# Four graph layers on one core: two dense passes merged, a score column dropped, one stage's order of work rewritten

## The chip, the cores and the metric

The kernel runs on one core of a Trainium2 chip. The metric is device microseconds of that core for one execution: 6005.5 us as the median of three runs (5999.24 to 6007.97). The engines are named as the profile names them: PE (TensorE matrix products), PEld (its weight loads), DVE (VectorE), ACT (ScalarE), POOL (GpSimd), SP (SyncE, which issues most DMAs).

## The reference, cut to what matters

Four layers on a graph of 100,000 nodes (64 features) and 50,000 edges sorted by destination, each followed by a residual sum and a layer norm over the features:

```python
x = _layernorm(x + _L0_gnn_ref(...))   # two GCN convolutions, 64 -> 128 -> 64, relu between
x = _layernorm(x + _L1_gnn_ref(...))   # attention over the edges of a destination
x = _layernorm(x + _L2_gnn_ref(...))   # attention with 10 relation types, edge features, two leaky outputs
x = _layernorm(x + _L3_gnn_ref(...))   # message MLP on edges, update MLP on nodes
# in _L1_gnn_ref:
z = feature @ W_out + b_out
s_src = z @ attn_w[:d]; s_dst = z @ attn_w[d:]
e = gelu(s_src[src] + s_dst[dst])                  # softmax of e over the edges of each destination
h = segment_sum(a[:, None] * z[src], dst) + (feature @ res_W + res_b)
```

Most nodes have no incoming edge at all. For those every layer is a dense function of the node's own row; only nodes that are the destination of an edge need gathers, scans and a softmax.

## The kernel before, in words

The kernel therefore has two kinds of work. **Dense passes** (class Nodes, from L791) run over all nodes in 98 blocks of 1024: 128 partitions of 8 rows. **Slot passes** run over the edges in 98 blocks of 512 (4 tiles of 128): rows are gathered by POOL with indirect DMAs (four a block), transposed by PE, scanned along the edges by DVE (a running sum that flags reset at each new destination) and projected by PE.

The stages follow one another, with all engines waiting for each other between them:

- preparation: indices, degrees, constants (weights centred, so that the layer norm needs no mean).
- own_phase (L1020): the GCN layer for nodes without edges, beside a gather of the destinations' own rows. PE transposes a block (L874), projects to 128 features (L885), convolves back to 64 (L897) and sums with bias and residual (L918, L922); ACT copies, applies relu and squares; DVE reduces the squares, inverts, scales (L1016) into `n_res`. SP stores it to `x1_table`. Beside it go `node_table` (for gathers by source) and `h_table`.
- node_attention_phase (L1139): the attention layer for nodes without edges, for which only the residual part is left. It loads the block from `x1_table` (L842), transposes it, adds one product with `res_pair` (L932) to a bias (L928), normalizes, and stores to `x2_table`.
- first_conv_phase, second_conv_phase: the edge part of the GCN layer, in both directions along the slots, each with another dense pass riding along (relations, update).
- attention_phase (L1907): the edge part of the attention layer. Softmax steps run on chunks of 14 blocks.
- relation_phase (L2093): the edge part of the relation layer, in chunks of 7 blocks; message_phase: the last layer.

A row of `x1_table` is 65 wide: 64 features and, as column 64, the score `s_src` of the node, made by widened weights (`cen2`, `w2_cen`, `b2_wide`, `cen_pair`, all 65 wide). In attention_phase ACT copies this column out of the gathered rows (keep_score, L2030).

The order of the work is written out by hand. `over_turns` takes pairs of a step and a lag and, for each turn, calls every step on block (turn - lag); an engine's instructions then run in just that order:

```python
def over_turns(*stages):
    for turn in range(max(lag + blocks for _, lag, blocks in stages)):
        for stage, lag, blocks in stages:
            if 0 <= turn - lag < blocks:
                stage(turn - lag)
```

Semaphores tie the engines together: each step waits for its inputs and for its output buffer to be read (`res` has four halves, `rows` six in the dense passes). In relation_phase a block passes twice: once upward (turn, scan, join, mask, project, match: its score) and, X = 15 blocks later, downward with its softmax share (weigh, scan, mix, write, leak, add_up: its output). The steps of the chunk's softmax, `soft.after(lag, step, engine)`, are called once in 7 turns. ACT moves halves of the scan between the partitions into `r_flipped` (L2300, L2307), which `mix` on DVE (L2391, L2393) adds and multiplies; `pair_up` is L2382, `leak` L2399, the mask L2367, the projection L2239 and L2241.

## Time and profile before

| | us |
|---|---|
| median of the runs | 6005.5 |
| the profiled execution, whole | 5996.79 |
| its span | 5994.6 |
| PE busy | 5185.0 (86%), granted clock 0.83 |
| DVE busy | 3270.7 (55%) |
| ACT busy | 1938.4 (32%) |
| POOL busy | 2647.9 (44%) |

| stage | from us | to us |
|---|---|---|
| preparation | 0 | 273 |
| own_phase | 273 | 800 |
| node_attention_phase | 800 | 1230 |
| first_conv_phase | 1230 | 1816 |
| second_conv_phase | 1816 | 2610 |
| attention_phase | 2610 | 3367 |
| relation_phase | 3367 | 4961 |
| message_phase | 4961 | 5994 |

Times are from the start of the span; the stage borders are read from the first and last instructions of the stages' tiles. Busy time of PE is modelled: products are pipelined, and the duration of a row is longer than the distance from its start to the next one's. A row of the timeline merges equal instructions that follow one another (x16: sixteen of them). A 32-bit product counts as two instructions.

### The profile page before, as it was taken

How to read it: one execution, taken by the hardware profiler on the slowest of the kernel's cores; microseconds unless marked ns; L12 is line 12 of the kernel's file. 1: busy time of each engine (PE TensorE's matmuls, PEld its weight loads, DVE VectorE, ACT ScalarE, POOL GpSimd, SP SyncE). 2: the span in 40 equal slices, each digit the busy share in tenths (PEclk: the TensorE clock that was granted, in tenths of full speed). 3: DMA queues.
4: the chain of work that ended last, by engine and by line, in shares of the span. 5: the costliest groups of instructions: out<-in, count | busy, mean ns of one | idle time of the engine just before them, and what ended most of it. 6: DMA issues, size and time to landing. Idle time of an engine off the chain costs nothing. (4 is left out here: it accounts for less than half of the span.)

```text
span 5994.6 us, 80279 instructions
## 1 busy us (share of the span) xinstructions
PE 5185.0 (86%) x25439; PEld 3292.0 (55%) x25439; DVE 3270.7 (55%) x6745; ACT 1938.4 (32%) x3629; POOL 2647.9 (44%) x2761
## 2 busy tenths in 40 slices
PE   6899966689998999957998888889888887888887
PEld 1277754467776777734666544445454454444444
DVE  9855533356664555545455576766766753333332
ACT  0055533334443333311211124444434332222222
POOL 0177710056654444457551322222222106777777
PEclk9899976689998999977555698878888857878888
DMA  1199954478984555544442333333333213222221
GB/s 32 39 280 288 289 152 122 123 178 216 223 213 125 140 138 132 137 89 108 93 104 61 82 90 79 80 73 80 80 72 80 60 28 73 61 62 61 71 61 31
DMA packets 1226440, 675.62 MB, mean 113 GB/s; under 512 B 1009462, under 2 KB 1042509, under 8 KB 1226024
## 3 DMA queue, kind: packets, MB, share of 16 engines
q1 hardware_dynamic: 1138216, 582.13, 36.4%
q0 software_dynamic: 87808, 88.36, 8.1%
q8 instruction: 210, 3.44, 0.2%
q14 instruction: 206, 1.69, 0.1%
HBM read 410.58 MB, written 262.23 MB: 112 GB/s over the span
## 5 line engine op out<-in xcount | busy, mean ns | idle before, releaser
L2147 POOL DMA_INDIRECT r_got<-x_table,slot_idx x392 | 378.8, 966 | 1151.4 <-DVE r_rows L2340 874.7
L1003 DVE TENSOR_REDUCE n_power<-n_square 128x8 f32<-128x512 f32 x392 | 268.9, 686 | 858.3 <-ACT n_square L978 858.3
L1315 POOL DMA_INDIRECT a_got<-node_table,src_idx x392 | 370.6, 945 | 641.0 <-POOLq L1141 455.4
L1496 POOL DMA_INDIRECT b_rows<-h_table,slot_idx x392 | 369.7, 943 | 420.0 <-PE b_rows_t L1539 295.8
L1039 POOL DMA_INDIRECT o_rows<-in_x_dram,dst_idx x392 | 378.9, 967 | 385.9 <-POOLq L346 266.2
L2455 POOL DMA_INDIRECT m_rows<-x_table,slot_idx x392 | 376.6, 961 | 363.0 <-POOLq L2137 243.8
L2239 PE MATMUL r_source_t<-r_masked,rel_pair 64*128 64x512 f32 x980 | 486.4, 643 | 0.0
L2241 PE MATMUL r_own_t<-r_masked,rel_pair 64*128 64x512 f32 x980 | 486.2, 643 | 0.0
L1938 POOL DMA_INDIRECT t_got<-x_table,slot_idx x392 | 376.4, 960 | 237.2 <-issue 107.8
L2463 POOL DMA_INDIRECT out_dram<-s_res,put_out x392 | 390.1, 995 | 139.2 <-issue 110.1
L978 ACT ACTIVATE n_square<-n_sum_t 128x512 f32<-128x512 f32 x392 | 234.0, 597 | 635.0 <-PE n_sum_t L944 278.9
L2590 DVE TENSOR_TENSOR_SCAN m_both<-m_keep,m_both,m_rows_t 128x512 f32<-128x512 bf16 x97 | 124.2, 1280 | 559.0 <-PE m_rows_t L2517 559.0
L1213 ACT ACTIVATE s_square<-s_sum_t 128x256 f32<-128x256 f32 x392 | 148.9, 380 | 751.9 <-PE s_sum_t L2012 417.3
L1219 DVE TENSOR_REDUCE s_power<-s_square 128x4 f32<-128x256 f32 x392 | 162.9, 416 | 293.3 <-ACT s_square L1213 293.3
L874 PE MATMUL n_turned_t<-ident,n_rows 128*128 128x128 f32 x1568 | 279.2, 308 | 48.4 <-DMA n_rows<-x_table 34.8
L2239 PEld LDWEIGHTS r_source_t<-r_masked,rel_pair 64*128 64x128 f32 x980 | 194.9, 209 | 224.5 <-issue 195.2
L2367 DVE SCALAR_TENSOR_TENSOR r_masked<-r_half,r_both_t 128x512 f32<-128x512 bf16 x490 | 301.2, 682 | 10.1 <-PE r_both_t L2224 10.0
L1016 DVE TENSOR_TENSOR n_res<-n_sum_t,n_scale 128x512 f32<-128x512 f32 (+1 forms) x392 | 271.8, 693 | 14.1 <-DVE n_scale L1009 0.7
L874 PEld LDWEIGHTS n_turned_t<-ident,n_rows 128*128 128x128 f32 x1568 | 210.0, 159 | 126.3 <-issue 76.5
L952 ACT ACTIVATE n_turned_s<-n_turned_t 128x512 f32<-128x512 f32 x392 | 230.4, 588 | 98.7 <-PE n_turned_t L874 98.5
L2289 ACT ACTIVATE r_scan<-r_both_t 128x512 f32<-128x512 f32 (+1 forms) x113 | 67.3, 595 | 533.8 <-DVE r_both_t L2358 533.8
L2010 PE MATMUL s_sum_t<-w_out_cen,t_scan 128*128 128x64 f32 x784 | 232.5, 396 | 0.0
(386 smaller groups left out, 12328.8 us busy)
## 6 DMA issues: line engine op xcount, KB each, us to landing
n_rows<-x_table SPq DMA_DIRECT2D x294, 256.0 KB, 3.4
x_table<-n_res SPq DMA_DIRECT2D x196, 256.0 KB
node_table<-n_wide SPq DMA_DIRECT2D x98, 272.0 KB, 3.7
x_table<-n_res SPq DMA_DIRECT2D x98, 260.0 KB
h_table<-n_conv SPq DMA_DIRECT2D x98, 256.0 KB
x_table<-s_res SPq DMA_DIRECT2D x196, 128.0 KB
r_feats<-in_edge_attr_dram SPq DMA_DIRECT2D x390, 64.0 KB
n_rows<-in_x_dram SPq DMA_DIRECT2D x97, 256.0 KB, 3.6
```

Source lines behind the costliest of these rows:

```text
L874: last = nc.tensor.transpose(self.turned_t[:, q * P:(q + 1) * P], self.rows[:, n % AHEAD, 2 * q:2 * q + 2, :].rearrange("p j d -> p (j d)" ...
L1016: nc.vector.tensor_tensor(self.res[:, n % 4].rearrange("p (g j) d -> p g j d", g=2), self.sums(n), self.scale[:, n % 2].rearrange("p (g j) ...
L1039: nc.gpsimd.indirect_dma_start(out=rows[:, n % 4, t, :], out_offset=None, in_=x, in_offset=bass.IndirectOffsetOnAxis(ap=dst_idx[:, n * TIL ...
L1315: nc.gpsimd.indirect_dma_start(out=got[:, n % 4, t, :], out_offset=None, in_=node_table, in_offset=bass.IndirectOffsetOnAxis(ap=src_idx[:, ...
L1496: nc.gpsimd.indirect_dma_start(out=rows[:, n % 4, t, 0:D], out_offset=None, in_=h_table, in_offset=bass.IndirectOffsetOnAxis(ap=slot_idx[: ...
L1938: nc.gpsimd.indirect_dma_start(out=got[:, n % RING, t, :], out_offset=None, in_=x1_table, in_offset=bass.IndirectOffsetOnAxis(ap=slot_idx[ ...
L2147: nc.gpsimd.indirect_dma_start(out=got[:, n % RING, t, :], out_offset=None, in_=x2_table, in_offset=bass.IndirectOffsetOnAxis(ap=slot_idx[ ...
L2239: nc.tensor.matmul(source_t[:, :], rel_pair[0:D, k, :], masked[0:D, n % 2, k, :], start=(k == 0), stop=(k == PAIRS - 1), skip_group_check= ...
L2241: last = nc.tensor.matmul(own_t[:, :], rel_pair[D:P, k, :], masked[D:P, n % 2, k, :], start=False, stop=(k == PAIRS - 1), skip_group_check ...
L2367: nc.vector.scalar_tensor_tensor(out=masked[:, n % 2, k, :], in0=half[:, n % 3, :], scalar=float(k), in1=both_t[:, :], op0=ALU.is_equal, o ...
L2455: nc.gpsimd.indirect_dma_start(out=rows[:, n % 4, t, 0:D], out_offset=None, in_=x3_table, in_offset=bass.IndirectOffsetOnAxis(ap=slot_idx[ ...
L2463: nc.gpsimd.indirect_dma_start(out=out, out_offset=bass.IndirectOffsetOnAxis(ap=put_out[:, n * TILES + t:n * TILES + t + 1], axis=0), in_= ...
```

## The change

1. The dense attention pass moves into own_phase. A second Nodes object, `fed`, takes its rows from the first one's `n_res` in SBUF instead of loading `x1_table`, four to five turns behind it. node_attention_phase is gone.
2. `x1_table` is 64 wide; the widened weights, biases and sums lose the column, so that the sum of a GCN block fits one PSUM bank instead of two and takes one bias product instead of two. The score is made in attention_phase by DVE: a product of the gathered rows with `source_row` and a sum over the features.
3. In relation_phase the steps on PE and DVE have another order, and `r_flipped` has two halves.
4. In the gathers of own_phase and of both convolutions, the third and fourth transfers of a block wait until the dense pass has finished an earlier block.

```diff
-W1 = D + 1
+FED_LAG = 4
-    x1_table = dram("x1_table", (SLOTS + PADDED, W1))
+    x1_table = dram("x1_table", (SLOTS + PADDED, D))
...
     class Nodes:
-        def __init__(self, c, layer):
+        def __init__(self, c, layer, fed_by=None):
...
-            self.sum_t = [pb(c, f"n_sum_t{h}", [P, 2, 512] if gcn else [P, 512]) for h in range(2)]
+            self.sum_t = [pb(c, f"{tag}_sum_t{h}", [P, 512]) for h in range(2)]
...
         def turn(self, pe, n):
+            else:
+                pe.wait_ge(self.fed_by.ready[n], self.fed_by.ready.done(n))
+                if n >= 1:
+                    pe.wait_ge(self.copied[n - 1], self.copied.done(n - 1))
             for q in range(ROWS // 2):
+                else:
+                    pair = self.fed_by.res[:, n % 4, 2 * q:2 * q + 2, :].rearrange("p j d -> p (j d)")
...
         def sum_up(self, pe, n):
             if self.gcn:
-                for g in range(2):
-                    nc.tensor.matmul(to[:, g, 0:4 * W1], ones3[:, :], b2_wide[:, :, :].rearrange("k j d -> k (j d)"),
-                                     start=False, stop=False, skip_group_check=True)
...
+                nc.tensor.matmul(to[:, :], ones3[:, :], b2_wide[:, :, :].rearrange("k j d -> k (j d)"), start=False, stop=False,
+                                 skip_group_check=True)
+                for q in range(ROWS // 2):
+                    last = nc.tensor.matmul(to[:, pair(q)], rows_s[:, pair(q)], cen_pair[:, :, :].rearrange("k j d -> k (j d)"),
+                                            start=False, stop=True, skip_group_check=True)
...
         def scale_rows(self, dve, n):
+            if self.fed is not None and n >= 4:
+                dve.wait_ge(self.fed.turned[n - 4], self.fed.turned.done(n - 4))
...
     def own_phase():
             nodes = Nodes(c, "gcn")
+            fed = Nodes(c, "attention", nodes)
...
                         for t in range(TILES):
+                            if t == TILES // 2 and n >= 5:
+                                pool.wait_ge(nodes.ready[n - 5], nodes.ready.done(n - 5))
...
-                    over_turns((store, AHEAD + 4, BLOCKS), (store_own, AHEAD + 1, BLOCKS), (load, 0, BLOCKS), (store_table, 3, BLOCKS))
+                    over_turns((store_fed, AHEAD + FED_LAG + 2, BLOCKS), (store, AHEAD + 4, BLOCKS), (store_own, AHEAD + 1, BLOCKS), (load, 0, BLOCKS),
+                               (store_table, 3, BLOCKS))
...
-                    over_turns((sum_up, 3, BLOCKS), (convolve, 2, BLOCKS), (project, 1, BLOCKS), (turn, 0, BLOCKS))
+                    over_turns((sum_up, 3, BLOCKS), (convolve, 2, BLOCKS), (project, 1, BLOCKS), (turn, 0, BLOCKS),
+                               (sum_fed, FED_LAG + 1, BLOCKS), (turn_fed, FED_LAG, BLOCKS))
...
-                    over_turns((squares, 3, BLOCKS), (roots, 3, BLOCKS), (bend, 1, BLOCKS), (copy, 0, BLOCKS), (widen, 0, BLOCKS))
+                    over_turns((squares, 3, BLOCKS), (roots, 3, BLOCKS), (bend, 1, BLOCKS), (copy, 0, BLOCKS), (widen, 0, BLOCKS),
+                               (squares_fed, FED_LAG + 1, BLOCKS), (copy_fed, FED_LAG, BLOCKS), (roots_fed, FED_LAG + 1, BLOCKS))
...
-                               (scale_own, 1, BLOCKS), (set_numbers, 0, BLOCKS))
+                               (scale_own, 1, BLOCKS), (set_numbers, 0, BLOCKS),
+                               (powers_fed, FED_LAG + 1, BLOCKS), (invert_fed, FED_LAG + 1, BLOCKS), (scale_fed, FED_LAG + 1, BLOCKS))
-    def node_attention_phase():
...
     def attention_phase():
+                    def match_source(n):
+                        dve.wait_ge(gathered[n], gathered.done(n))
+                        if n >= 2:
+                            dve.wait_ge(score_kept[n - 2], score_kept.done(n - 2))
+                        nc.vector.tensor_tensor(matched[:, n % 2], got[:, n % RING],
+                                                source_row[:, :].unsqueeze(1).to_broadcast([P, TILES, D]), ALU.mult).then_inc(source_matched[n], 1)
+
+                    def keep_score(n):
+                        dve.wait_ge(source_matched[n], source_matched.done(n))
...
+                        nc.vector.tensor_reduce(source_score[:, (n // CHUNK) % 2, :, n % CHUNK], matched[:, n % 2], AX_X,
+                                                ALU.add).then_inc(score_kept[n], 1)
...
-                    over_turns((invert, X + 3, BLOCKS), (weigh, X, BLOCKS), (sum_up, 1, BLOCKS + X), (mask, X + 3, BLOCKS),
-                               (scale, X + 3, BLOCKS), (powers, X + 2, BLOCKS),
+                    over_turns((invert, X + 3, BLOCKS), (weigh, X, BLOCKS), (sum_up, 1, BLOCKS + X), (match_source, 1, BLOCKS), (mask, X + 3, BLOCKS),
+                               (scale, X + 3, BLOCKS), (powers, X + 2, BLOCKS), (keep_score, 1, BLOCKS),
...
     def relation_phase():
-            flipped = sb(c, "r_flipped", [P, EDGE_BLOCK])
+            flipped = sb(c, "r_flipped", [P, 2, EDGE_BLOCK])
...
-                    over_turns((turn, 1, BLOCKS + X), soft.after(6, soft.turn_ends, pe), soft.after(8, soft.turn_sums, pe), soft.after(9, turn_shares, pe),
-                               (write, X + 3, BLOCKS), (match, 4, BLOCKS), (add_up, X + 4, BLOCKS), (join, 1, BLOCKS),
-                               soft.after(6, soft.turn_peaks, pe), soft.after(8, soft.turn_totals, pe), (project, 2, BLOCKS))
+                    over_turns((turn, 1, BLOCKS + X), (write, X + 3, BLOCKS), (match, 4, BLOCKS), (join, 1, BLOCKS),
+                               soft.after(6, soft.turn_ends, pe), soft.after(8, soft.turn_sums, pe), soft.after(9, turn_shares, pe),
+                               (add_up, X + 4, BLOCKS), soft.after(6, soft.turn_peaks, pe), soft.after(8, soft.turn_totals, pe),
+                               (project, 2, BLOCKS))
...
-                        if m >= 1:
-                            act.wait_ge(mixed_made[m - 1], mixed_made.done(m - 1))
-                        nc.scalar.activation(flipped[D:P, :], scan[0:D, (m + X) % SCANS, :], ACT.Copy).then_inc(moved_made[m], 1)
+                        if m >= 2:
+                            act.wait_ge(mixed_made[m - 2], mixed_made.done(m - 2))
+                        nc.scalar.activation(flipped[D:P, m % 2, :], scan[0:D, (m + X) % SCANS, :], ACT.Copy).then_inc(moved_made[m], 1)
...
-                    over_turns((sum_up, 1, BLOCKS + X), (pick_out, 3, BLOCKS), soft.after(6, soft.run_peaks, dve), soft.after(8, soft.copy_fades, dve),
-                               soft.after(8, soft.run_totals, dve), soft.after(9, keep_shares, dve), (pair_up, 3, BLOCKS), (mix, X + 2, BLOCKS),
-                               (leak, X + 3, BLOCKS), (weigh, X, BLOCKS), (mask, 1, BLOCKS), (powers, X + 4, BLOCKS),
+                    over_turns((sum_up, 1, BLOCKS + X), (pick_out, 3, BLOCKS), (mix, X + 2, BLOCKS),
+                               soft.after(6, soft.run_peaks, dve), soft.after(8, soft.copy_fades, dve),
+                               soft.after(8, soft.run_totals, dve), soft.after(9, keep_shares, dve), (weigh, X, BLOCKS), (mask, 1, BLOCKS),
+                               (powers, X + 4, BLOCKS), (pair_up, 3, BLOCKS), (leak, X + 3, BLOCKS),
```

The gathers of the two convolutions get the same lines as own_phase's, waiting for block n - 5 in the first and n - 4 in the second.

## Rows read from the trace of the kernel before

**Rows 1.** Windows: stretch, length, busy us by engine (instructions), clock, DMA share, GB/s
```profile
core 0: us, PE busy (x) PEld busy (x) DVE busy (x) ACT busy (x) POOL busy (x), PEclk, DMA share, GB/s
273.00:800.00 527.00, 513.45 (x3332) 375.03 (x3332) 289.09 (x687) 295.99 (x490) 378.93 (x392) 0.96 0.91 273
300.00:740.00 440.00, 440.00 (x2920) 322.26 (x2919) 253.22 (x602) 258.65 (x429) 334.06 (x347) 0.99 0.95 286
800.00:1230.00 430.00, 269.10 (x1274) 202.55 (x1274) 156.88 (x295) 135.42 (x294) 1.86 (x2) 0.69 0.45 120
2900.00:2926.00 26.00, 26.00 (x91) 17.04 (x91) 16.63 (x31) 3.12 (x12) 13.24 (x15) 0.50 0.51 113
...
4052.00:4161.00 109.00, 97.14 (x407) 53.43 (x407) 75.09 (x134) 44.26 (x67) 27.12 (x28) 0.83 0.33 77
```

**Rows 2.** Timeline of PE in own_phase: start us, us, line, operation, operands, count
```profile
499.91 0.28 PE L918 MATMUL n_sum_t<-b_wide,ones 3*128 3x260 bf16 x1
...
501.52 1.90 PE L897 MATMUL n_sum_t<-w_cen,n_hidden 128*128 128x65 f32 x16
503.35 1.13 PE L885 MATMUL n_hidden_t<-n_turned_s,w 64*128 64x512 f32 x4
504.41 0.66 PE L874 MATMUL n_turned_t<-ident,n_rows 128*128 128x128 f32 x4
505.00 0.28 PE L918 MATMUL n_sum_t<-b_wide,ones 3*128 3x260 bf16 x1
```

**Rows 3.** Timeline of PE in first_conv_phase, one block's dense and edge products
```profile
1505.96 0.38 PE L936 MATMUL n_sum_t<-slope_pair,n_turned_s 128*128 128x128 f32 x2
...
1507.74 1.00 PE L1385 MATMUL a_conv_t<-w_cen,a_hidden 128*128 128x64 f32 x8
1508.59 1.08 PE L888 MATMUL n_hidden_t<-n_turned_s,fc_pair 128*128 128x512 f32 x2
...
1510.47 0.39 PE L1376 MATMUL a_hidden_t<-a_root,split 9*128 9x512 bf16 x1
1510.78 0.70 PE L1378 MATMUL a_hidden_t<-a_scan,w 128*128 128x512 f32 x1
```

**Rows 4.** Timeline of PE in relation_phase, before the downward half starts
```profile
3444.02 0.66 PE L2217 MATMUL r_rows_t<-ident,r_rows 128*128 128x128 f32 x4
...
3446.78 0.60 PE L2224 MATMUL r_both_t<-ident,r_got 128*64 128x128 f32 x4 [1.16 <-ACT r_scan L2289]
...
3452.96 0.66 PE L2217 MATMUL r_rows_t<-ident,r_rows 128*128 128x128 f32 x4
```

**Rows 5.** Timeline of PE in relation_phase, both halves running: add_up and join
```profile
4053.74 0.43 PE L2271 MATMUL s_sum_t<-cen,r_leaky 128*128 128x64 f32 x2
...
4056.64 0.63 PE L2224 MATMUL r_both_t<-ident,r_got 128*64 128x128 f32 x4
```

**Rows 6.** Timeline of DVE in relation_phase, a turn without softmax steps
```profile
4052.03 1.29 DVE L2358 TENSOR_TENSOR_SCAN r_both_t<-r_keep,r_scan,r_rows_t 128x512 f32<-128x512 f32 x1 [2.80 <-PE r_rows_t L2217]
...
4055.89 0.69 DVE L2382 TENSOR_TENSOR r_pair<-r_picked,r_bent 128x512 f32<-128x512 f32 x1 [1.99 <-ACT r_bent L2295]
...
4059.78 0.69 DVE L2399 SCALAR_TENSOR_TENSOR r_leaky<-r_plain 128x512 f32<-128x512 f32 x1 [1.89 <-ACT r_plain L2313]
4060.39 0.42 DVE L2340 TENSOR_TENSOR r_rows<-r_got,f_own_share 128x256 f32<-128x256 f32 x1
...
4065.25 1.28 DVE L2358 TENSOR_TENSOR_SCAN r_both_t<-r_keep,r_scan,r_rows_t 128x512 f32<-128x512 f32 x1
```

**Rows 7.** Timeline of DVE in relation_phase, softmax steps of a chunk, first and last
```profile
4104.30 0.14 DVE L1778 COPY f_peak<-f_small_t 7x1 f32<-7x1 f32 x1
...
4107.77 0.16 DVE L1240 RECIPROCAL s_scale<-s_deviation 128x4 f32<-128x4 f32 x1
...
4137.11 0.14 DVE L1857 COPY f_small<-f_small_t 7x1 f32<-7x1 f32 x1
...
4144.18 1.27 DVE L2358 TENSOR_TENSOR_SCAN r_both_t<-r_keep,r_scan,r_rows_t 128x512 f32<-128x512 f32 x1
```

**Rows 8.** Waits in attention_phase, 2650 to 2730 us: total us, times, longest
```profile
ACT t_source_score L2030 <- DMA t_got<-x_table,slot_idx: 76.1, 17, 5.6
```

More of the change, by code:

```diff
@@ L897, in convolve @@
                     last = nc.tensor.matmul(self.sums(n)[:, q // 2, 2 * (q % 2) + odd, :], self.hidden[:, n % 2, odd, q * P:(q + 1) * P],
-                                            w2_cen[:, :], start=(q % 2 == 0 and odd == 0), stop=True, skip_group_check=True)
+                                            w2_cen[:, :], start=(q == 0 and odd == 0), stop=True, skip_group_check=True)
             last.then_inc(self.convolved[n], 1)
@@ L916, in sum_up @@
             if self.gcn:
-                for g in range(2):
-                    nc.tensor.matmul(to[:, g, 0:4 * W1], ones3[:, :], b2_wide[:, :, :].rearrange("k j d -> k (j d)"),
-                                     start=False, stop=False, skip_group_check=True)
-                    for q in (2 * g, 2 * g + 1):
-                        at = 2 * (q - 2 * g)
-                        last = nc.tensor.matmul(to[:, g, at * W1:(at + 2) * W1], rows_s[:, pair(q)],
-                                                cen_pair[:, :, :].rearrange("k j d -> k (j d)"), start=False, stop=True,
-                                                skip_group_check=True)
+                nc.tensor.matmul(to[:, :], ones3[:, :], b2_wide[:, :, :].rearrange("k j d -> k (j d)"), start=False, stop=False,
[3 more added lines that the diff above has]
+                                            start=False, stop=True, skip_group_check=True)
             else:
@@ L1314, in gather @@
                         for t in range(TILES):
+                            if t == TILES // 2 and n >= 5:
+                                pool.wait_ge(nodes.ready[n - 5], nodes.ready.done(n - 5))
                             nc.gpsimd.indirect_dma_start(
@@ L1494, in gather @@
                         for t in range(TILES):
+                            if t == TILES // 2 and n >= 4:
+                                pool.wait_ge(nodes.ready[n - 4], nodes.ready.done(n - 4))
                             col = block_of(n) * TILES + t
@@ L1549, in add_up @@
                             k = slice(t * P, (t + 1) * P)
-                            nc.tensor.matmul(to[:, t, :], root[:, (n // GROUP) % 2, place_of(block_of(n))][:, k], split9[:, V_B2:V_B2 + W1], start=(t == 0), stop=False,
+                            nc.tensor.matmul(to[:, t, :], root[:, (n // GROUP) % 2, place_of(block_of(n))][:, k], split9[:, V_B2:V_B2 + D], start=(t == 0), stop=False,
                                              skip_group_check=True)
@@ L1915, in attention_phase @@
             norm = SlotNorm(c)
-            got = sb(c, "t_got", [P, RING, TILES, W1])
+            got = sb(c, "t_got", [P, RING, TILES, D])
+            matched = sb(c, "t_matched", [P, 2, TILES, D])
             source_score = sb(c, "t_source_score", [P, 2, TILES, CHUNK])
@@ L2615, in build @@
     until_tabled.close()
-    node_attention_phase()
     first_conv_phase()
```

165 lines of the change are left out of this document (71 added, 94 removed).

## The prediction

> **What bounds the kernel now.** I read the stages first. The windows by stage show two dense passes over all nodes one after the other: the dense GCN stage (own_phase), 527 us, with TensorE (PE) busy 513 us at a granted clock of 0.96, and the dense attention stage (node_attention_phase), 430 us, with PE busy 269 us at 0.69 [rows 1]. In the middle of the first, PE is busy 440.00 of 440.00 us while the DMA engines are busy 0.95 of the time at 286 GB/s [rows 1]. The timeline of PE inside it shows one node block every 505.00 - 499.91 = 5.09 us, each group starting when the one before it ends [rows 2]. The second stage takes 430/98 = 4.39 us for a block in which every engine is mostly idle: a short chain, repeated. Then the relation stage: one softmax chunk (7 blocks) takes 109 us, of which PE is busy 97, at a clock of 0.83, and VectorE (DVE) 75, so neither is full and waits between them set the pace [rows 1]. DVE's timeline names the waits: in a block without softmax steps, 13.22 us from scan to scan, it stands 1.99 us ahead of r_pair (for ScalarE's tanh) and 1.89 us ahead of r_leaky (for ScalarE's r_plain), with the mask that PE's next projection needs still behind them [rows 6]. Of the granted clock, 1.0 stands for 2.4 GHz and 0.5 for 1.2 GHz.
>
> **The merged stage.** Removed: 430 us of stage, its 98 loads of x1 (256 KB each) and one stage change. Added to every GCN block, on PE: a bias product of 512 columns, eight products of 128 columns, four transposes. The relations' dense pass in the first convolution has the same forms at full clock: sixteen products take 1507.74 - 1505.96 = 1.78 us, so eight take 0.89; a 512-column bias 1510.78 - 1510.47 = 0.31 [rows 3]. Four transposes take 505.00 - 504.41 = 0.59 [rows 2]. Together 1.79 us. Saved on PE without the score column: the GCN sum falls from 501.52 - 499.91 = 1.61 us (two biases, eight 130-column products, [rows 2]) to 0.31 + 0.89 = 1.20, less 0.41; the convolve, sixteen products of 65 columns in 503.35 - 501.52 = 1.83 us [rows 2], goes to twice 1508.59 - 1507.74 = 0.85 us (eight of 64, [rows 3]), less 0.13. A block is then 5.09 + 1.79 - 0.41 - 0.13 = 6.34 us. Ramp and drain of the stage now are 527 - 98 x 5.09 = 28 us; the two further turns of the fed chain drain in about 2 x 4.39 = 9. So 98 x 6.34 + 28 + 9 = 658 us in place of 957: **299 us less**.
>
> What lies beside PE has room: ScalarE is busy 296/98 = 3.0 us a block and gets 135/98 = 1.4 more; DVE 289/98 = 2.9 and 157/98 = 1.6 more; POOL 379/98 = 3.9 [rows 1], all under 6.34. Two waits are added. DVE's scaling of block n waits until the fed transposes of block n-4 have read the same buffer; queued behind it on DVE are copy_conv, scale_own and the fed steps, but that read is three turns old by then. PE's fed transpose of a block waits for DVE's scaling of it, a turn earlier; if late, it holds the next block's sum. SP issues one store more and one load less, at lag 12, past none of the loads. DMA bounds the block from the other side: engine time now is 0.95 x 5.09 = 4.84 us a block, and the added store costs between 0 and all of the 0.45 x 4.39 = 1.98 us that load and store together cost in the removed stage [rows 1]: at most 6.82 us a block, 47 us more than forecast. I take PE's 6.34, as the store is of long rows, unlike the load.
>
> **Relation order.** With mix moved up, pair_up and leak moved behind the mask, and two halves of r_flipped, the waits of 1.99 and 1.89 us fall away; DVE's work is 13.22 - 3.88 = 9.34 us a turn [rows 6]. PE is late next. Its new turn: transposes, write, match, then join, which waits for scan and copy of the same turn. Before the second half of the pipeline starts, PE already runs so: join starts 3446.78 - 3444.02 = 2.76 us after the turn's start, 1.16 of it idle behind one 512-column product [rows 4]; the second one (write, of the same shape) fills most of that idle time, so join stays at 2.76. From join to the next turn are 3452.96 - 3446.78 = 6.18 us [rows 4], and add_up comes between, 4056.64 - 4053.74 = 2.90 [rows 5]: 11.84 us against 13.22. A chunk would be 7 x 11.84 = 82.9 us. But DVE's softmax steps still come in lumps: 4107.77 - 4104.30 = 3.47 us in one turn and 4144.18 - 4137.11 = 7.07 in another [rows 7], over a slack of 11.84 - 9.34 = 2.5 us: 1.0 and 4.6 us of PE idle, and I add 0.4 for the turn in between, where sum_rows waits for ScalarE's exponentials: 6 us. The longest stop will cost clock: between 0 and a whole turn at half rate (11.84 - 2.76 = 9 us); I take 4, about the middle, as the chunk's clock is between its levels now too, 0.83 [rows 1]. A chunk: 93 us, 16 less than 109. Both halves of the pipeline run together for about 80 of the 98 turns, 11.4 chunks: **182 us less**. Ends: 298 us (all seven turns at 11.84) and 63 (only the four turns without a long step gain 1.38 each).
>
> **Attention, edges.** The source score becomes two DVE instructions of 128x256 a block. The nearest row, such an operation on gathered rows (r_rows, 0.42 us [rows 6]), prices them at 0.84 us, 82 us of DVE work. In the steady part PE is busy 26.00 of 26.00 us at a clock of 0.50 while DVE is busy 16.6 [rows 1], so most is covered; where DVE does a chunk's softmax it is not, about 0.84 x 7 chunks = 6 us. The waiting moves too: ScalarE stood 76.1 of 80 us behind gathers at the start of the stage, which cost nothing there [rows 8]; DVE has scans and softmax queued behind that wait. The first chunk needed those gathers anyway, so I charge one share-out that no longer runs beside a gather, 7 us (ends 0 and 76). **13 us more.** What clock this stage is granted may change by itself, either way; that is in the range, not in the sum.
>
> The second convolution loses a 65th column on 8 instructions a block; at (1.83 - 1.70)/16 = 0.008 us each that is **6 us less** (0 to 12). Splitting a gather's four transfers in pairs I cost at nothing: its data are used about three turns later, and POOL needs 3.9 us of a block; without that cover one pair late would cost up to two transfers, 2 x 0.97 us a block [rows 1]. In the preparation six small instructions go and one comes: nothing.
>
> Sum against the profiled execution (5996.8 us): -299 - 182 + 13 - 6 = -474, so 5523; the median of the runs is 8.7 higher than that execution, so **5532 us**.
>
> **Rivals.** *Softmax turns keep their length.* The long turns may be set by the chain through the 1x7 rows on PE, DVE and ScalarE rather than by DVE's queue. For: the moved steps are still one after another. Against: DVE is busy 75 of 109. Only 63 us come back: 5651. Chance 0.15.
>
> *DMA sets the merged block.* For: 0.95 busy now. Against: PE has no gap. 6.82 us a block: 5579. Chance 0.10.
>
> *All relation turns at PE's pace.* DVE runs ahead and hides its lumps: 298 us instead of 182: 5416. Chance 0.09.
>
> *A busy PE that is not full.* PE's weight loads cover 322 of 440 us [rows 1], 322/86 = 3.75 us for each of the stretch's 86 blocks; if they were the real limit, the merged block would need no more than 3.75 + 1.79 = 5.54 us, 78 us less: 5454. Against it stands that each group starts at the end of the one before [rows 2]. Chance 0.05. The Trainium skill (Trainium Kernel Development and Optimization, Performance Expectations) says that matmul busy time is a bad measure of nearness to the limit and weight-load share a good one; by that rule this rival would be the forecast, and the start times of the trace speak against it.
>
> *The fed chain does not overlap* and its 4.39 us are added to the 5.09: 9.48 us a block, 98 x 3.14 = 308 more: 5840. It would take one late wait in each turn; none is in sight. Chance 0.05.
>
> *Slower: the merged stage at half clock.* Place: PE in own_phase. The attention stage shows a PE with no gap that still gets 0.50 [rows 1]. If the fed waits drop the merged stage to that level and it stays there, a block is 12.68 us, the stage 1280 instead of 957: 5532 + 622 = 6154. Each block at half clock costs 6.34 us, so it decides from (5994 - 5532)/6.34 = 73 of the 98 blocks on. Against: the stage holds 0.99 in its middle [rows 1] with such work. Chance 0.04. The Trainium skill (TensorE: Matmul & The Clock Gate, What's actually happening) has it that half rate is the default and activity releases it; by that alone this rival has no chance, but the 26 busy microseconds at 0.50 do not agree with it.
>
> **The numbers.** The forecast (5532, by itself 5460 to 5610) has 0.52; the others 0.48 as given. The range 5410 to 5680 takes in the first four rivals. A measurement here tells no change within 0.2%, 12 us. Faster: all but the half clock and a rest of the fed chain, 0.95; same 0.01; slower 0.04.
>
> **What would show it.** Right: PE with no gap and a block every 6.3 us in the merged stage, clock near 1; DVE no longer idle ahead of r_pair and r_leaky; light relation turns of 11.8 us, with one long PE stop ahead of r_both_t in every chunk; t_matched behind a wait for t_got at the start of attention only. Wrong: a merged block near 7 us with DMA waits, or at 0.5 clock; relation chunks above 103 us; an attention stage more than 40 us longer.

## The result, and the profile after

The changed kernel takes 5522.7 us (median of 8 runs, 5507.35 to 5531.3), against 5998.2 us for the kernel before beside it (8 runs, 5990.78 to 6007.97): a ratio of 0.9205, 95% interval 0.9193 to 0.9216. The forecast was 5532 us, range 5410 to 5680.

The page of the changed kernel: span, then busy time, share and instructions by engine.

```profile
span 5519.3 us, 80161 instructions
PE 4955.5 (90%) x25341; PEld 3150.8 (57%) x25341; DVE 3320.1 (60%) x6936; ACT 1920.6 (35%) x3531; POOL 2658.2 (48%) x2761
```

Its stages as windows (columns as in [rows 1]): merged own_phase, first convolution, second convolution, attention, relation; between the first two, the middle of the merged stage.

```profile
273.00:941.00 668.00, 656.06 (x4508) 495.40 (x4508) 434.02 (x981) 421.70 (x784) 370.24 (x392) 0.98 0.84 254
300.00:880.00 580.00, 580.00 (x4029) 438.92 (x4029) 386.37 (x874) 375.29 (x700) 337.09 (x358) 1.00 0.87 261
941.00:1530.00 589.00, 572.49 (x3626) 433.12 (x3626) 379.66 (x785) 263.69 (x490) 370.12 (x392) 0.98 0.85 211
1530.00:2328.00 798.00, 761.51 (x4802) 570.54 (x4802) 388.39 (x882) 287.11 (x589) 369.68 (x392) 0.92 0.49 131
2328.00:3057.00 729.00, 597.69 (x2508) 393.31 (x2508) 462.89 (x958) 114.31 (x251) 377.50 (x392) 0.63 0.38 90
3057.00:4484.00 1427.00, 1317.80 (x5744) 744.43 (x5744) 1069.09 (x1894) 592.60 (x923) 397.04 (x392) 0.85 0.35 82
```

What the reader is to see: in the middle of the merged stage PE is busy 580.00 of 580.00 us at clock 1.00. Set against the stages of before, each from the first instruction of the stage to the first of the next one; so measured, the stages of before start at 273.1, 798.5, 1227.8, 1816.0, 2612.7, 3367.5 and 4961.4 us, up to 2.7 us from the rounded borders that the forecast used:

| stage | before | after | measured | forecast |
|---|---|---|---|---|
| own_phase + node_attention, merged | 954.7 | 667.9 | -287 | -299 |
| first_conv | 588.2 | 588.4 | 0 | 0 |
| second_conv | 796.7 | 798.1 | +1 | -6 |
| attention | 754.8 | 729.3 | -26 | +13 |
| relation | 1593.8 | 1427.8 | -166 | -182 |
| message | 1033.3 | 1034.6 | +1 | 0 |
| whole | 5994.6 | 5519.3 | -475 | -474 |

The sum agrees far better than its terms: the misses of +12, 0, +7, -39, +16 and +1 us cancel but for a few. So the experiments ask about the terms.

One block of the merged stage, timeline of PE in the changed kernel (columns as in [rows 2]):

```profile
502.76 0.38 PE L932 MATMUL s_sum_t<-res_wide,ones 3*128 3x512 bf16 x1
503.08 1.16 PE L936 MATMUL s_sum_t<-res_pair,s_turned_s 128*128 128x128 f32 x8
504.07 0.60 PE L881 MATMUL s_turned_t<-ident,n_res 128*128 128x128 f32 x4
504.60 0.39 PE L924 MATMUL n_sum_t<-b_wide,ones 3*128 3x512 bf16 x1
504.92 1.16 PE L927 MATMUL n_sum_t<-cen_pair,n_turned_s 128*128 128x128 f32 x8
505.91 1.90 PE L904 MATMUL n_sum_t<-w_cen,n_hidden 128*128 128x64 f32 x16
507.74 1.13 PE L892 MATMUL n_hidden_t<-n_turned_s,w 64*128 64x512 f32 x4
508.80 0.66 PE L881 MATMUL n_turned_t<-ident,n_rows 128*128 128x128 f32 x4
509.39 0.38 PE L932 MATMUL s_sum_t<-res_wide,ones 3*128 3x512 bf16 x1
```

Each group starts when the one before it ends; the fed work stands between the loaded block's transposes and its sum, without a gap. A block is 509.39 - 502.76 = 6.63 us.

A turn of the relation stage, timeline of DVE (answers [rows 6]):

```profile
3636.64 1.29 DVE L2358 TENSOR_TENSOR_SCAN r_both_t<-r_keep,r_scan,r_rows_t 128x512 f32<-128x512 f32 x1 [1.07 <-PE r_rows_t L2216]
...
3639.13 0.69 DVE L2393 TENSOR_TENSOR r_mixed<-r_flipped,r_scan 64x512 f32<-64x512 f32 x1
...
3643.50 0.69 DVE L2382 TENSOR_TENSOR r_pair<-r_picked,r_bent 128x512 f32<-128x512 f32 x1
3644.10 0.69 DVE L2399 SCALAR_TENSOR_TENSOR r_leaky<-r_plain 128x512 f32<-128x512 f32 x1
```

No wait is left ahead of r_pair and r_leaky, where 1.99 and 1.89 us stood; the wait that is left is for PE's next transposes, ahead of the scan. But in a light turn those two waits had not held up PE: the turn of before in which they stand ran on PE without a stop (timeline of PE, before):

```profile
4051.34 0.66 PE L2217 MATMUL r_rows_t<-ident,r_rows 128*128 128x128 f32 x4
...
4062.59 0.66 PE L2217 MATMUL r_rows_t<-ident,r_rows 128*128 128x128 f32 x4
```

That is 11.25 us at full clock. What PE of before did wait for, in the two chunks from 4030.65 to 4248.92 us, was DVE's softmax rows (waits: total, times, longest; three more sum to 3.2 us):

```profile
PE f_small_t L1828 <- DVE f_total L1821: 8.9, 2, 4.5
PE f_small_t L1753 <- DVE f_peak L1743: 5.9, 2, 3.0
PE f_small_t L1894 <- DVE f_share L1875: 5.6, 2, 3.0
```

In the changed kernel, PE over a light turn, from one turn's transposes to the next:

```profile
3706.91 0.66 PE L2216 MATMUL r_rows_t<-ident,r_rows 128*128 128x128 f32 x4
...
3708.36 1.02 PE L2249 MATMUL f_score_t<-r_pair,ones_cols 128*7 128x512 f32 x2
3709.67 0.60 PE L2223 MATMUL r_both_t<-ident,r_got 128*64 128x128 f32 x4 [0.29 <-ACT r_scan L2289]
3710.10 0.33 PE L2270 MATMUL s_sum_t<-cen,r_leaky 128*128 128x64 f32 x2
3710.37 0.43 PE L2271 MATMUL s_sum_t<-cen,r_scan 64*128 64x64 f32 x2
...
3712.91 1.16 PE L2232 MATMUL r_own_t<-ident,r_feats 128*128 128x128 f32 x8
...
3718.49 0.66 PE L2216 MATMUL r_rows_t<-ident,r_rows 128*128 128x128 f32 x4
```

Join starts 2.76 us after the turn's start, as [rows 4] had it, and a light turn at full clock is 11.58 us. But the average of a chunk's seven turns is 95.4/7 = 13.6 us, in the window of one chunk:

```profile
3619.90:3715.30 95.40, 90.84 (x404) 51.46 (x402) 72.67 (x131) 44.40 (x67) 27.42 (x28) 0.87 0.36 87
```

and the waits of PE there (two chunks; total, times, longest) don't explain the difference:

```profile
PE r_both_t L2223 <- ACT r_scan L2289: 7.9, 14, 2.8
```

That is 4.0 us a chunk, of which 7 x 0.29 = 2.0 belong to the light turn already. The rest is the granted clock, 0.87: turns that take 11.6 us at full clock take 13.2 where the clock falls to half for some microseconds in them, and in most turns it does.

### The profile page after: what moved, and what is told of

It is laid out like the page before. It is cut to its first block and busy times, and to the rows that moved or that the text cites. A ratio compares the mean times of both kernels' runs of the same rounds, so it can differ in the third digit from the quotient of the medians.

```text
span 5519.3 us, 80161 instructions
## 1 busy us (share of the span) xinstructions
PE 4955.5 (90%) x25341; PEld 3150.8 (57%) x25341; DVE 3320.1 (60%) x6936; ACT 1920.6 (35%) x3531; POOL 2658.2 (48%) x2761
## 5 line engine op out<-in xcount | busy, mean ns | idle before, releaser
L2146 POOL DMA_INDIRECT r_got<-x_table,slot_idx x392 | 397.0, 1013 | 978.4 <-DVE r_rows L2340 713.2
L2238 PE MATMUL r_source_t<-r_masked,rel_pair 64*128 64x512 f32 x980 | 525.8, 687 | 0.0
L2240 PE MATMUL r_own_t<-r_masked,rel_pair 64*128 64x512 f32 x980 | 525.6, 687 | 0.0
L1007 DVE TENSOR_REDUCE n_power<-n_square 128x8 f32<-128x512 f32 x294 | 200.6, 682 | 454.7 <-ACT n_square L982 454.7
L2238 PEld LDWEIGHTS r_source_t<-r_masked,rel_pair 64*128 64x128 f32 x980 | 209.6, 224 | 249.6 <-issue 235.8
L982 ACT ACTIVATE n_square<-n_sum_t 128x512 f32<-128x512 f32 x294 | 175.7, 598 | 409.8 <-PE n_sum_t L948 275.0
L2367 DVE SCALAR_TENSOR_TENSOR r_masked<-r_half,r_both_t 128x512 f32<-128x512 bf16 x490 | 300.9, 678 | 11.4 <-PE r_both_t L2223 11.4
L2358 DVE TENSOR_TENSOR_SCAN r_both_t<-r_keep,r_scan,r_rows_t 128x512 f32<-128x512 f32 (+1 forms) x112 | 143.9, 1285 | 235.1 <-PE r_rows_t L2216 234.8
L881 PE MATMUL n_turned_t<-ident,n_rows 128*128 128x128 f32 x1176 | 196.3, 293 | 40.5 <-DMA n_rows<-x_table 26.8
L948 PE MATMUL n_sum_t<-u_w_cen,n_hidden 128*128 128x64 f32 x1568 | 221.4, 264 | 0.0
L2005 PE MATMUL s_sum_t<-res_pair,t_scan 128*128 128x64 f32 x784 | 213.6, 368 | 0.0
```

The lines of the kernel that those rows point to most:

```text
L948: last = nc.tensor.matmul(to[:, q * P + odd * D:q * P + odd * D + D], hidden[:, odd, pair(q)], u_w2_cen[:, :], start=False, stop=True, ski ...
L2146: nc.gpsimd.indirect_dma_start(out=got[:, n % RING, t, :], out_offset=None, in_=x2_table, in_offset=bass.IndirectOffsetOnAxis(ap=slot_idx[ ...
L2238: nc.tensor.matmul(source_t[:, :], rel_pair[0:D, k, :], masked[0:D, n % 2, k, :], start=(k == 0), stop=(k == PAIRS - 1), skip_group_check= ...
L2240: last = nc.tensor.matmul(own_t[:, :], rel_pair[D:P, k, :], masked[D:P, n % 2, k, :], start=False, stop=(k == PAIRS - 1), skip_group_check ...
L2367: nc.vector.scalar_tensor_tensor(out=masked[:, n % 2, k, :], in0=half[:, n % 3, :], scalar=float(k), in1=both_t[:, :], op0=ALU.is_equal, o ...
```

## The experiments

Stage times are taken as in the table above. Each kernel is the changed one with one edit, and its runs stand beside their own runs of before.

**What the relation's order is worth, and which half of it.** e1 puts order and buffer of before back:

```diff
-flipped = sb(c, "r_flipped", [P, 2, EDGE_BLOCK])
+flipped = sb(c, "r_flipped", [P, EDGE_BLOCK])
-PE:  turn, write, match, join, [turn_ends, turn_sums, turn_shares], add_up, ...
+PE:  turn, [turn_ends, turn_sums, turn_shares], write, match, add_up, join, ...
-DVE: sum_up, pick_out, mix, [softmax], weigh, mask, powers, pair_up, leak, ...
+DVE: sum_up, pick_out, [softmax], pair_up, mix, leak, weigh, mask, powers, ...
```

> The changed kernel with its relation stage put back whole: both orders and the single r_flipped of before. If the stage windows tell the share of each part rightly, the relation stage goes back from 1427 to 1594 us and the whole from 5523 to 5690 us; the forecast's own price for the order was 182 us (5705). Rival: part of the 167 us belongs to what goes ahead of the stage (another clock, other addresses), and fewer than 140 us come back (under 5660).

Measured: 5694.1 us, ratio 0.9481 (0.9437 to 0.9526); the stage 1602 us. The order is worth 5694 - 5523 = 171 us by the whole and 1602 - 1428 = 174 by the stage; the forecast's 182 is somewhat too large. The rival falls.

e6 puts back only PE's line of that diff, e7 only DVE's; both keep the two halves.

> The changed kernel with PE's order in the relation stage put back (softmax products ahead of write, join behind add_up); DVE's order and the two halves of r_flipped stay. Theory: the stalls were DVE's, so DVE's order brings most of the gain: 1450 to 1490 us against 1427 with both and 1594 with neither. Rival: join, on which DVE's mask waits, is the common cause, and without it early in the turn DVE still waits: over 1540 us.

Measured: 5560.0 us, ratio 0.9266 (0.9235 to 0.9297); the stage 1461 us, as the theory had it in time.

> The changed kernel with DVE's order in the relation stage put back; PE's order and the two halves of r_flipped stay. Theory: DVE still stops about 1.9 us at r_pair and at r_leaky with the mask behind them, a light turn stays near 13 us, and the stage takes 1560 to 1600 us. Rival: with join early, the mask is the only thing that PE needs from DVE in time and most of the gain is there: under 1500 us.

Measured: 5592.8 us, ratio 0.9331 (0.9303 to 0.9358); the stage 1499 us. This theory falls: PE's order alone, with the second half of r_flipped, brings 95 us of the 166, not 0 to 34; the rival's 1500 is just met, but not for its reason, the mask: in none of the four kernels does PE wait for r_masked. Either order alone brings more than half (133 and 95 us), both together less than the sum. What they take away shows in two chunks of each kernel. The clock's cost is an estimate, (1 - clock) x length, which takes work at half clock to last twice as long (the light turns of the attention stage take 6.79 us at half and 3.69 at full clock):

| two chunks of | length, us | stops of PE, us | clock | its cost, us | left |
|---|---|---|---|---|---|
| before | 218.3 | 23.6, most for f_total, f_peak, f_share | 0.83 | 37 | 158 |
| e7, PE's order alone | 204.1 | 15.2, all ahead of join | 0.85 | 31 | 158 |
| e6, DVE's order alone | 197.8 | 13.2, most for f_share | 0.87 | 26 | 159 |
| changed kernel | 191.2 | 7.9, all ahead of join | 0.88 | 23 | 160 |

PE's own work stays the same. Each order takes away part of the stops for DVE's softmax rows, and the lost clock falls with them; that the clock follows the stops is not shown by itself, nor how far DVE's two waits made its softmax rows late.

**The clock of relation and second convolution.** In the second convolution a block of the changed kernel takes 7.6 us, and 26 of the 98 take 8.8, with a fall to half clock. The one gap of PE there is 0.28 us ahead of the dense sum. e3 takes the gap away, and the two kinds of products, which stood in turn, then stand in two loops:

```diff
 def sum_up (update):
-    pe.wait_ge(self.bent[n], ...)
     bias; for q: product with cen_pair
+    pe.wait_ge(self.bent[n], ...)
     for q: two products with u_w2_cen
```

> The changed kernel with one edit in the second convolution's dense pass: PE's wait for ScalarE's relu stands behind the bias and the four products that don't need it, and the hidden products follow together. The stop of 0.28 us in every block goes, 98 x 0.28 = 27 us, whatever else. Theory: the granted clock falls to half for 3.4 us again and again because PE stops for a moment in every block; without the stop the falls go too, some 27 blocks of 8.8 us become 7.3 us like the others, and the stage falls from 798 to about 735 us. Rival: the falls have another cause (a full PE is held back), they stay, and the stage is about 771 us.

Measured: 5508.0 us, ratio 0.918 (0.9152 to 0.9208); the stage 777 us. In its middle, PE without any gap and the clock still below 1:

```profile
1600.00:2100.00 500.00, 500.00 (x3266) 379.11 (x3262) 264.12 (x602) 193.83 (x401) 250.90 (x266) 0.96 0.52 143
```

The theory of the gap falls. The stage gained 21 us: a block at full clock takes 7.2 us, and the falls became rarer (mostly a block of 8.8 us in every fifth place) without going away. So falls come to a PE that, by the profile, never stops. What is left in each block is a stretch where PE alternates products of 9 and of 128 rows (timeline of PE, changed kernel):

```profile
1581.54 0.20 PE L1542 MATMUL s_sum_t<-split,b_root 9*128 9x64 bf16 x1
1581.66 0.43 PE L1544 MATMUL s_sum_t<-cen,b_scan 128*128 128x64 f32 x2
1582.03 0.20 PE L1542 MATMUL s_sum_t<-split,b_root 9*128 9x64 bf16 x1
```

A pair takes 0.49 us. e9 groups them, on top of e3's edit, and e8 does the same to add_up in the relation stage (64 and 128 rows):

```diff
 for t in range(TILES):
     matmul(to[:, t, :], root[...], split9[...])      # e9;  e8: leaky[...], cen2[:, 0:D]
+for t in range(TILES):
     matmul(to[:, t, :], scan[...], cen2[...])
```

> The second convolution with the late wait of e3 and, in its add_up, the four bias products of 9 rows first and then the four of 128 rows, in place of one after the other in turn. A pair takes 0.50 us now; grouped, at 0.11 us an instruction and one change of rows, about 8 x 0.11 + 4 x 0.06 + 0.2 = 1.3 us in place of 2.0, so a block at full clock goes from 7.2 to about 6.5 us. Theory: the falls to half clock come where PE's work is thin, this stretch above all, and go with it: 776 us of e3 becomes 98 x 6.5 + 40 = about 680 us. Rival: they come whatever PE does while it has no gap; then some 20 falls of 1.6 us stay: about 710 us or more.

Measured: 5380.9 us, ratio 0.8984 (0.8965 to 0.9003), 142 us less than the changed kernel; the stage 657 us. Its timeline of PE and the window of its middle:

```profile
1702.45 0.28 PE L1545 MATMUL s_sum_t<-split,b_root 9*128 9x64 bf16 x4
1702.67 1.10 PE L1549 MATMUL s_sum_t<-cen,b_scan 128*128 128x64 f32 x8
1703.70 1.13 PE L892 MATMUL n_hidden_t<-n_turned_s,u_w 64*128 64x512 f32 x4
```

```profile
1600.00:2100.00 500.00, 500.00 (x3782) 396.19 (x3782) 304.38 (x698) 221.23 (x466) 290.95 (x309) 1.00 0.60 165
```

The stretch takes 1703.70 - 1702.45 = 1.25 us in place of 2.0, a block 6.47, and from the third block on not one fall is left. The theory holds, and more strongly than forecast (680).

> The changed kernel with one edit in add_up of the relation stage: the four products of r_leaky (128 rows) first, then the four of r_scan (64 rows), in place of one after the other in turn, which takes 0.36 us a product (32-bit). If the change of rows is what costs, as products of one kind start 0.22 us apart, a turn loses 8 x 0.14 = 1.1 us of PE and the stage 1427 - 98 x 1.1 = about 1320 us at least. Theory for the clock: the falls to half clock come where PE's work is thin, add_up above all; then they become rarer too and the stage falls to 1260 to 1310 us. Rival: PE only waits longer for join's or the mask's chain, and the stage stays within 20 us of 1427.

Measured: 5434.7 us, ratio 0.9063 (0.9035 to 0.9091), 88 us less than the changed kernel; the stage 1335 us. Timeline of PE, and a window a little longer than a chunk:

```profile
3570.12 1.02 PE L2249 MATMUL f_score_t<-r_pair,ones_cols 128*7 128x512 f32 x2
...
3571.87 1.00 PE L2270 MATMUL s_sum_t<-cen,r_leaky 128*128 128x64 f32 x8
3572.80 1.10 PE L2273 MATMUL s_sum_t<-cen,r_scan 64*128 64x64 f32 x8
3573.83 1.16 PE L2232 MATMUL r_own_t<-ident,r_feats 128*128 128x128 f32 x8
...
3580.86 1.02 PE L2249 MATMUL f_score_t<-r_pair,ones_cols 128*7 128x512 f32 x2
```

```profile
3570.70:3667.20 96.50, 87.90 (x446) 51.70 (x446) 80.90 (x146) 50.32 (x76) 31.76 (x32) 0.91 0.40 97
```

add_up takes 1.96 us in place of 2.81, a light turn 10.74 in place of 11.58, and the turns without softmax steps, many of which took 13.2, run at clock 1.00. The turns with softmax steps keep their half clock (16.4 or 20.2 us for one, about 15.4 for another), and PE stops longer in them: 14.6 us in two chunks of 177.5, in place of 7.9. So the falls of the light turns belonged to add_up's alternation, as in e9, but the stage gains hardly anything by that: in two chunks the clock's cost falls from 23 to 16 us, and the stops grow by as much. The shorter add_up alone, 98 x 0.85 = 83, is most of the 92 us, and the 1260 to 1310 us of the stronger theory were not reached. Whether the change of rows itself brings them, or the thin work that it spreads out, isn't told apart: grouping takes both away.

The Trainium skill (TensorEngine Tiling (Array Packing), Tiling Modes, Key Properties) says that changing the tiling mode drains TensorE. The rows agree that going from 64 to 128 rows and back costs time, though they show no drain as such: eight products of add_up take 2.81/8 = 0.35 us each in turn and 1.96/8 = 0.25 grouped.

**The clock of the attention stage.** The stretch from 2500 to 2900 us in five kernels, windows: the changed kernel, e2 (no source score), e4 (the bias product five times), e5 (one 128x512 product more a turn), e10 (one of 128x256).

```profile
2500.00:2900.00 400.00, 361.79 (x1533) 234.97 (x1532) 266.49 (x599) 74.30 (x161) 246.89 (x257) 0.65 0.43 102
```

```profile
2500.00:2900.00 400.00, 387.92 (x1390) 252.01 (x1390) 202.16 (x425) 66.35 (x144) 252.66 (x260) 0.52 0.40 97
```

```profile
2500.00:2900.00 400.00, 375.72 (x1599) 242.55 (x1599) 233.88 (x532) 66.38 (x144) 229.26 (x238) 0.62 0.38 94
```

```profile
2500.00:2900.00 400.00, 347.12 (x1718) 210.49 (x1718) 274.65 (x620) 77.03 (x167) 259.72 (x269) 0.89 0.44 106
```

```profile
2500.00:2900.00 400.00, 357.13 (x1691) 240.57 (x1690) 270.32 (x609) 74.84 (x163) 251.60 (x262) 0.76 0.43 104
```

The eighth column is the granted clock. e2:

```diff
-over_turns(..., (match_source, 1, BLOCKS), ..., (keep_score, 1, BLOCKS), ...)
+over_turns(...)                          # source_score is set to zero once
```

> The changed kernel without the two DVE instructions per block that make the source score; the score's source part is left out of the computation (a constant zero stands in its place). The forecast priced them at 13 us, so by it the attention stage falls from 729 to about 716 us. Rival: the stage is set by the clock that PE is granted, and the 28 us that it gained came with other stops of PE where DVE works longer; then taking the instructions out gives the time of before or more, 740 to 760 us, though work was removed.

Measured: 5522.6 us, ratio 0.9211 (0.9184 to 0.9238); the stage 726 us, against 729. (In the kernels that leave this stage alone it takes 728 to 743 us.) Forecast and rival are each half right, at two places. From PE's first transposes to those of the 27th turn, e2 takes 62 us and the changed kernel 113 (before: 106); from there to the 100th turn e2 takes 507 us and the changed kernel 460 (before: 493). So the score with its wait for the gathers costs 51 us at the start, and where the turns are steady its two instructions do not cost but go with 47 us less: the clock of the window above is 0.65 with them and 0.52 without.

> The changed kernel with more work for PE: in the attention stage the bias product of each block (bf16, 256 columns) runs five times instead of once, each clearing the bank, so the result stays. Theory: PE at the half clock there is held by too little going through it; the four products lift it to the full clock, a turn goes from 6.8 us towards 4.1, and the stage from 729 to between 580 and 650 us. Rival: a PE without a gap is held back whatever it does; the clock stays, and the four products cost 4 x 0.2 us a block, 98 x 0.8 = 80 us: about 810 us.

The edit: `for _ in range(4):` ahead of one more copy of the bias product in add_up. Measured: 5595.2 us, ratio 0.9328 (0.9302 to 0.9354); the stage 796 us, a turn 7.6 us in place of 6.8 at half clock. The rival holds: these products, of 3 rows, lift nothing.

> The changed kernel with one more product per turn in the attention stage: 128x512 in fp32 with 128 rows at work (a copy of the block's rows into the bank that the transposes then overwrite), 0.97 us at full clock and 1.9 us at half by the like product of the scores. Theory: what holds PE at half clock is the kind of its work (short products, each behind a weight load), and wide full products lift it: a turn goes from 6.8 to about 4.7 us, the stage from 729 to between 600 and 680 us. Rival: PE without a gap is held at half clock there whatever it does: 98 x 1.9 = 186 us more, about 915 us.

```diff
 def turn(n):
+    nc.tensor.matmul(rows_t[n % 2][:, :], ident, rows[:, n % 3], start=True, stop=True)
     for t in range(TILES): transpose(rows_t[n % 2][...], rows[:, n % 3, t, :], ident)
```

Measured: 5512.9 us, ratio 0.9206 (0.9172 to 0.9239); the stage 699 us. PE does about 1 us more a turn, and the stage is 30 us shorter: light turns take 4.6 us at clock 1.00. (The whole gains only 10, as the second convolution lost time to its clock in that execution, 814 us.) The theory of the kind of work holds in direction, not in size (600 to 680); the rival falls.

> As e5, but the added product has 256 columns in place of 512, so it costs half as much (0.48 us at full clock). e5 brought the attention stage from 729 to 701 us though it gave PE 98 x 0.97 us more to do. Theory: half of the added work is enough to lift the clock in most turns; a light turn takes 4.2 us, and the stage 650 to 690 us. Rival: it is too little, the turns stay at half clock, and the stage is 729 + 98 x 0.9 = up to 815 us.

Measured: 5540.9 us, ratio 0.9252 (0.9232 to 0.9271); the stage 745 us, hardly above the 728 to 743 of the kernels without an edit here. Between theory and rival: the clock rises to 0.76 only, many turns stay at half clock and pay for the product there.

**What is next behind PE in the merged stage.** e11 leaves the loop over `res_pair` out of the fed sum.

> The changed kernel without the eight products of the fed blocks in the merged stage (the residual product of the attention layer for nodes without edges is left out, only the bias stays). Theory: PE's instructions set the block, as forecast; without 1.0 us of them a block goes from 6.63 to 5.6 us and the stage from 668 to 570 us. Rival: the DMA engines are close behind, 0.87 x 6.63 = 5.8 us busy a block, and set the pace before PE does: 585 us or more, with waits of PE for loads.

Measured, one execution (5446.9 us): the stage 587 us, 81 less, a block (587 - 18)/98 = 5.80 us, 18 us being the stage's ramp and drain (below). Window of its middle:

```profile
300.00:800.00 500.00, 498.43 (x3311) 354.58 (x3308) 382.76 (x867) 363.08 (x695) 334.70 (x354) 1.00 0.98 299
```

The rival's 585 fits in time, and the DMA engines are 0.98 busy. But its sign is missing: PE shows no wait for a load, nor any stop of 0.15 us. Its blocks take 5.69 and 5.79 us by turns, the first without any stop (the late start behind the bias stays, so that PE's work alone is 5.69 and not 5.6). What holds it for about 0.1 us in every second block is not shown; if it is the DMA engines, the two limits lie close together. In the changed kernel PE's 6.63 us stand over DMA's 0.87 x 6.63 = 5.8; the forecast's bound from the other side, at most 6.82, was a whole microsecond too high.

**All together.** e12 has the edits of e9, e8 and e5.

> The changed kernel with the edits of e9 (second convolution: late wait, products grouped), e8 (relation's add_up grouped) and e5 (a 128x512 product per turn in attention) together. If each acts in its own stage alone, the times add up: 5523 - 142 (e9) - 88 (e8) - 10 (e5, by its median; 28 by its stage) = 5265 to 5283 us. Rival: a stage that ends at another clock hands that on to the next, and the gains overlap: over 5310 us.

Measured: 5270.7 us (5263.6 to 5277.69, 4 runs), ratio to before 0.8795 (0.878 to 0.881); 252 us faster than the changed kernel.

```profile
span 5275.8 us, 80557 instructions
PE 4689.7 (89%) x25587; PEld 2981.6 (57%) x25587; DVE 3316.9 (63%) x6936; ACT 1912.8 (36%) x3531; POOL 2667.4 (51%) x2761
```

The sum of the three gains is met, but they act apart only in two stages: second convolution 658 us (657 in e9) and relation 1332 (1335 in e8). Attention takes 717 us, 18 more than in e5, so that its gain is 12 us here and 30 there, and the reason is open.

## Why the prediction was right, and where it was not

- **Merged stage: mechanism right, three terms of the block mis-sized.** The step that failed is the price of the products, taken from rows with other neighbours. PE sets the stage, nothing stops it, and the half-clock rival did not come (1.00). A block is 6.63 us, not 6.34. The convolve was to fall from 1.83 to 1.70 us with 64 columns; it takes 507.74 - 505.91 = 1.83, just as with 65 [rows 2]: such instructions start 0.11 us apart with 64, 65 and 128 columns alike, and twice the row of eight [rows 3] counts a group's short first step (0.06) twice and lacks the change to products of 64 rows that follows here. The fed products take 0.99, not 0.89, and the GCN sum 505.91 - 504.60 = 1.31, not 1.20: behind a bias of 3 rows the second product starts 0.21 us after the first, 0.1 later than the others, and my rows for the price [rows 3] had no bias in front. The transposes take 0.53, not 0.59. Together 0.28 x 98 = 27 us; ramp and drain were 668 - 98 x 6.63 = 18 us in place of 37, so that 10 were left; the other 2 of the table's 12 come from the rounded border of before.
- **Relation: the size nearly right, the mechanism wrong.** The step that failed is the first: that DVE's waits of 1.99 and 1.89 us set the light turn, which would fall from 13.22 to 11.84 us without them. They went, but 13.22 was DVE's distance from scan to scan; PE's own light turn at full clock was 11.25 us and is 11.58 now. The four light turns of a chunk took 50 us before and take 50 or 51 after; the three long ones took 59 and take 42 or 48. So the gain lies where the rival "softmax turns keep their length" said there would be none: PE's stops, before most of them for DVE's softmax rows, fell from 11.8 to 4.0 us a chunk, and the clock's cost from about 18 to 12.

  The chunk's forecast of 93 us against 95.4 is luck: the turn came at 11.58 (forecast 11.84, 1.8 us a chunk less), DVE's softmax lumps stop PE 4.0 - 2.0 = 2.0 us and not 6, and where the clock was to cost 4 us, 95.4 - 7 x 11.58 - 2.0 = 12.3 are left over, clock together with the chunk's own small products (at 0.87, a quarter of the time at half rate costs at most 12.4).

  The clock's cost was hung on the longest stop; e8 shows that many turns without any long stop lose it, to add_up. In its mechanism the rival "all relation turns at PE's pace" was nearly right, and the clock took its gain. Of the 166 us, 13.6 x 11.4 = 155 came from the chunks, the other 11 from the ends.
- **Attention: the first chunk right in size, the steady part wrong in sign.** The step that failed is that DVE's added work lengthens the steady turns. The start is 7 us longer (113 against 106), as charged; whether for the reason given, no run shows. The premise that the wait for the gathers cost nothing in before is not borne out: without any score (e2) the start takes 62 us, 44 less than before. For the steady part I took DVE's added work as 6 us more; it took 33 less, with a higher clock there (0.57 from 2780 to 3180 us of before, 0.65 from 2500 to 2900 us after). The range allowed for it, the sum did not. The row that I had, 26 us of busy PE at 0.50 [rows 1], could have warned that in this stage the clock is the price of everything; e2, e4 and e5 show it.
- **Second convolution:** the 65th column was worth nothing, for the reason above: a block without a fall takes 7.56 us in both kernels (+1 in place of -6 for the stage).
- **The split of the gathers and the preparation**, priced at nothing: the preparation takes 273 us in both, and the first convolution, which gets the split and little else, 588 us in both. No run takes the split alone.
- **The other rivals:** DMA did not set the merged block, and the PE that is busy but not full (5.54 us a block) fell with the measured 6.63: the added products cost what their start times say, though weight loads cover only 438.92 of the 580 us.
- **Signs named beforehand:** PE without a gap in the merged stage, DVE idle no more at the two places, and a wait of t_matched for t_got at the start of attention, all found. The last (waits, 2365 to 2445 us; answers [rows 8]):

```profile
DVE t_matched L2069 <- DMA t_got<-x_table,slot_idx: 34.5, 15, 3.4
```

The long PE stop ahead of r_both_t in every chunk was found smaller than said, 2.8 us at most. That the whole came out within 10 us is thus in part luck: misses of both signs that cancel.

## What to carry to other kernels

Price a PE stage by start-to-start distances of the same group in the same neighbourhood, not by widths: a narrower product may save nothing, and a change of the number of rows costs about 0.1 us each time (the next product starts 0.20 us after the last, in place of 0.11). Before you price a wait of one engine, look whether the engine that sets the pace stopped for it. Group products of one kind before the next kind begins: between e3 and e9 that took 120 us from one stage, 98 x 0.73 = 72 by shorter work and the other 48 through the granted clock. Where PE is busy all the time at half clock, look at what it does, not at how long it waits.

## What was not expected of the hardware

- The clock fell to half, for some microseconds again and again, with PE busy 500.00 of 500.00 us (e3), and from the third block on did not fall once in the same stage with the same products in another order (e9). The Trainium skill (Perfetto Trace Analysis, Matmul Optimizations) says that the matmul engine scales power with utilization, so products should run back to back in batches. On the batches e9 agrees; back to back alone was not enough in e3.
- In attention, adding a 128x512 fp32 product to every turn made the stage shorter (729 to 699 us, clock 0.65 to 0.89 in its middle), and adding four 256-column products of 3 rows made it longer (796). Which property of the work decides was not told apart. Nor was it settled why stops of PE go with a higher clock there afterwards, as in the changed kernel against e2.
